# Column attention behind three dilated convolutions: the convolution moved from the rows into the columns, in 32x32 tiles of TensorE

## The edit

q, k and v of an image all stay in SBUF (v with a border of zeros), x is loaded in slabs of 5 rows through a ring of four, and no padded copy of v goes to HBM. The columns stage works in 10 batches of 16 image columns (4 column groups g times 4 neighbours j). Convolution (27 taps), scores and attention are matmuls with K = 32 and M = 32 and 160 moving columns, on the 16 tiles of the array. The softmax's sum comes from the exponential's accumulator, GpSimd multiplies by its reciprocal, and VectorE turns the probabilities in 32x32 blocks. Attended values are stored by channel, so that the projection reads them without a turn: one stage is 8 rows of one half of the output channels, 12 matmuls with K = 32 and M = 128. From the fourth image on, four such stages follow each batch's attention; three images are again left for the end. The body of each image is written out without inner loops. Lengths: 768 matmuls an image for q, k and v; 80 + 432 + 240 a batch for scores, convolution and attention; 48 a batch for four projection stages.

```diff
-    vpad = nc.dram_tensor("v_padded", [B, IC, HP, WP], F32, kind="Internal").ap()
-    att = nc.dram_tensor("attended", [ND * B * W, H, IC], F32, kind="Internal").ap()
+    att = nc.dram_tensor("attended", [IC, ND * B * PIX], F32, kind="Internal").ap()
...
+            def load_slab(b, n):
+                i = n % RING
+                sp.wait_ge(slab_done, b * SLABS + (n + 1))
+                sp.dma_start(ring[:, i, PAD:PAD + KT * R5 * W].rearrange("p (t n) -> p t n", t=KT),
+                             x_rows[b, :, :, n * (R5 * W):(n + 1) * (R5 * W)]).then_inc(xa_in[i], 16)
...
+            def load_tile(k, n):
+                m = n % 2
+                sp.wait_ge(pr_done, k * NST + (8 * (n - 1) if n >= 2 else 0) + 1)
+                for g in range(G):
+                    rows = bass.AP(tensor=att.tensor,
+                                   offset=att.offset + target_of(k) * (3 * PIX) + WG * g * (3 * H) + CH * n,
+                                   ap=[[ND * B * PIX, IC], [3 * H, WG], [1, CH]])
+                    sp.dma_start(zc[IC * g:IC * g + IC, m], rows).then_inc(zc_in[m], 16)
...
+            def normalise(b, t, half):
+                a, z = ((0, H1), (0, H2))[half]
+                for g in range(G):
+                    pool.wait_ge(rden_done, b * (8 * NBAT) + (8 * t + 4 * half + g + 1))
+                    p = prob[:, g, a:z]
+                    pool.tensor_tensor(p, p, rden[:, g, H1 * half:H1 * half + z].unsqueeze(2).to_broadcast([128, z, H]),
+                                       ALU.mult).then_inc(norm_done, 1)
...
+            def scores(b, t, half):
+                pe.sem_inc(begun, 1)
+                qs = (range(H1), range(H1, NN))[half]
+                for a, q in enumerate(qs):
+                    for g in range(G):
+                        for j in range(BATCH):
+                            w = BATCH * t + j
+                            mm = pe.matmul(ps[IC * j:IC * j + IC, X + g, H * a:H * a + H],
+                                           q_img[IC * g:IC * g + IC, w, IC * q:IC * q + IC],
+                                           k_img[IC * g:IC * g + IC, w, :], start=True, stop=True)
+                mm.then_inc(s_done, 1)
+
+            def conv(t):
+                pe.sem_inc(begun, 1)
+                for d in range(ND):
+                    for tap in range(9):
+                        kh, kw = tap // 3, tap % 3
+                        row = PAD + (kh - 1) * DIL[d]
...
+                            for j in range(BATCH):
+                                col = BATCH * t + j + PAD + (kw - 1) * DIL[d]
+                                mm = pe.matmul(ps[IC * j:IC * j + IC, Y + g, H * d:H * d + H],
+                                               wconv[IC * g:IC * g + IC, 9 * d + tap, :],
+                                               v_img[IC * g:IC * g + IC, col, row:row + H],
+                                               start=(tap == 0), stop=(tap == 8))
...
+            def attend(t):
+                pe.sem_inc(begun, 1)
+                m = t % 2
+                for r in range(ND):
+                    for n in range(NN):
+                        for j in range(BATCH):
+                            for g in range(G):
+                                mm = pe.matmul(ps[IC * g:IC * g + IC, Y + j, H * r:H * r + H],
+                                               t_buf[IC * j:IC * j + IC, m, g, r, IC * n:IC * n + IC],
+                                               probT[IC * j:IC * j + IC, m, g, n, :], start=(n == 0), stop=(n == NN - 1))
+                mm.then_inc(att_done, 1)
...
+                for c in range(3):
                     for g in range(G):
...
+                        at0 = 3 * ROWS * u
+                        pixels = zc[IC * g:IC * g + IC, n % 2, :, at0:at0 + 3 * ROWS].rearrange(
+                            "p w (h c) -> p w h c", c=3)[:, :, :, c]
+                        mm = pe.matmul(ps[:, at + g, 0:ROWS * WG], wout[IC * g:IC * g + IC, c, 128 * f:128 * f + 128],
+                                       pixels, start=(c == 0), stop=(c == 2))
+                mm.then_inc(pr_done, 1)
...
+                for t in range(NBAT):
+                    if t + 1 < NBAT:
+                        pe.wait_ge(exp_done, b * (8 * NBAT) + 8 * (t + 1))
+                        if k is not None and t >= 1:
+                            pe.wait_ge(z_added, k * (4 * NST) + 4 * (4 * t - 1) + 4)
+                        scores(b, t + 1, 0)
...
+                        conv(t + 1)
+                        pe.wait_ge(exp_done, b * (8 * NBAT) + 8 * (t + 1) + 4)
+                        scores(b, t + 1, 1)
+                        pe.wait_ge(t_kept, b * (3 * NBAT) + 3 * (t + 2))
...
+                    attend(t)
...
+                        else:
+                            pe.wait_ge(z_added, k * (4 * NST) + 4 * (4 * t + st - 1) + 4)
+                        project(k, 4 * t + st)
...
+            def residual(k, s):
+                i, f, at = s % RING, s % KT, (X, Y)[s % 2]
...
+                for g in range(G):
+                    part = z[:, :, WG * g:WG * g + WG]
+                    dve.scalar_tensor_tensor(
+                        out=part, in0=ps[:, at + g, 0:ROWS * WG].rearrange("p (w h) -> p h w", h=ROWS),
+                        scalar=colbias[:, 6 + f:7 + f], in1=part, op0=ALU.add, op1=ALU.add).then_inc(z_added, 1)
...
+            def exponentials(b, t, half):
+                z = (H1, H2)[half]
+                for g in range(G):
+                    act.wait_ge(max_done, b * (8 * NBAT) + (8 * t + 4 * half + g + 1))
+                    act.wait_ge(pt_done, b * (8 * NBAT) + (8 * t + 4 * half + 4 + g + 1))
+                    for a in range(z):
+                        q = H1 * half + a
+                        ins = act.activation(prob[:, g, a, :], ps[:, X + g, H * a:H * a + H], ACT.Exp,
+                                             bias=nmax[:, g, q:q + 1], accum_out=den[:, g, q:q + 1])
```

More of the change, by code:

```diff
@@ L34, with build @@
 PAD = max(DIL)
[L35 to L42, removed]
-NB = ND * IC
[L44 to L48, removed]
-NPR = 3 * IC + NB + C
[L50 to L55, removed]
-    vpad = nc.dram_tensor("v_padded", [B, IC, HP, WP], F32, kind="Internal").ap()
-    att = nc.dram_tensor("attended", [ND * B * W, H, IC], F32, kind="Internal").ap()
+WV, HV = WG + 2 * PAD, H + 2 * PAD
+NN = H // IC
+EPS = 1e-5
+PIX = H * W
+R5 = 5
+SLABS = H // R5
+RING = 4
+SLAB = 2 * PAD + KT * R5 * W
+UNITS = SLABS // 2
+UQ = 2 * R5 * WG
+UV = 2 * R5 * WV
+BATCH = 4
+NBAT = WG // BATCH
+H1, H2 = 3, 2
+ROWS = 8
+TROWS = 32
+NST = KT * (H // ROWS)
+NTILE = H // TROWS
+STAGE = ROWS * W
+CH = 3 * TROWS
+SLOTST = NST // NBAT
+LEAD = 3
+NB = ND * IC
+NPC = 6 + KT
+NPR = 3 * IC + NB + C
+NP = NPR + NPC
+assert NBAT % 2 == 0 and NST % RING == 0 and RING * STAGE <= RING * SLAB and SLOTST == 4
+def build(nc, x, wqkv_d, wconv_d, wout_d, bn_row, bn_col, alpha, out):
+    att = nc.dram_tensor("attended", [IC, ND * B * PIX], F32, kind="Internal").ap()
     x_rows = x.rearrange("b (t p) h w -> b p t (h w)", p=128)
     out_rows = out.rearrange("b (t p) h w -> b p t (h w)", p=128)
-    v_bands = vpad.rearrange("b c h w -> (b c) (h w)")
     def to_all_partitions(a):
@@ L99, in build @@
         unleak = sb("unleak", [128, 4])
[L102 to L120, removed]
+        leaks = [probT[:, m].rearrange("p g n i -> p (g n i)") for m in (0, 1)]
+        z_ring = [ring[:, i, 0:STAGE] for i in range(RING)]
+        scratch = q_img[:, :, :].rearrange("p w h -> p (w h)")
         prm = scratch[:, 0:4 * NP].rearrange("p (k n) -> p k n", k=4)
         gamma, beta, mean, var = (prm[:, n, :] for n in range(4))
[L123 to L141, removed]
+        pinv, proot, ptmp, pscale, pbias = (scratch[:, (4 + n) * NP:(5 + n) * NP] for n in range(5))
+        ps = ctx.enter_context(nc.psum_tensor("ps", [128, 8, 512], F32))
+        X, Y = 0, 4
         params_in = sem("params_in")
@@ L147, in build @@
         setup_root = sem("setup_root")
[L148 to L155, removed]
-        leak_ready = sem("leak_ready")
[L157 to L165, removed]
+        cleared = sem("cleared")
+        xa_in = [sem(f"xa_in{i}") for i in range(RING)]
+        slab_done = sem("slab_done")
+        leak_ready = sem("leak_ready")
+        kept = sem("kept")
+        k_signed = sem("k_signed")
+        v_ready = sem("v_ready")
         s_done = sem("s_done")
@@ L186, in build, with target_of @@
         z_done = sem("z_done")
[L187 to L209, removed]
+        z_out = [sem(f"z_out{i}") for i in range(RING)]
+        CREDIT = {slab_done: RING, o_kept: 1, z_added: 4, pt_done: 8, att_done: 2, o_out: 64, z_done: 1, pr_done: 1,
+                  **{z: 16 for z in z_out}}
+        WEIGHT_DMAS = 3 + G + G
+        SETUP_STEPS = 15 + KT + 3 + ND + 2 + 2
         block = ctx.enter_context(nc.Block())
+        def target_of(k):
+            return (3 * k) % B
         @block.sync
@@ L229, in _ @@
```

(213 more changed lines are left out.)

624 lines of the change are left out of this document (159 added, 465 removed).

## The computation

```python
B, C, H, W, IC = 8, 256, 160, 160, 32
q, k, v = (prelu(bn(conv1x1(x, w)), alpha) for each of q, k, v)   # 256 -> 32 channels
qr = q.transpose(0, 3, 2, 1).reshape(B * W, H, IC)                 # one problem per image column
kr = k.transpose(0, 3, 1, 2).reshape(B * W, IC, H)
att = softmax(matmul(qr, kr), axis=-1)                             # 160 x 160 per column
branches = []
for w, d in ((d1_w, 1), (d2_w, 3), (d3_w, 5)):
    t = relu(bn(dconv(v, w, d)))                                   # 32 -> 32 channels
    branches.append(matmul(att, t.transpose(0, 3, 1, 2).reshape(B * W, H, IC)))
# the reshape mixes branches and images: the 96 channels of one output image
# are a third of one image's attended values after another
res = concatenate(branches, axis=0).reshape(B, W, H, 3 * IC).transpose(0, 3, 2, 1)
out = prelu(bn(conv1x1(res, o_w)) + x, o_alpha)                    # 96 -> 256 channels
```

## The kernel as it stood

| | |
|---|---|
| median of 3 runs | 5020.3 us |
| profiled execution, span | 5033.7 us |
| PE busy | 4268.1 us, 85%, 64320 records |
| weight loads busy | 3325.5 us, 66% |
| DVE, ACT, POOL busy | 2545.8, 1885.4, 1039.2 us |
| data moved by DMA | 1132.84 MB, mean 225 GB/s |
| chain that ended last | PE 59%, DMA 29%, SP's queue 4%, DVE 3% |

### Profiler output for the unedited kernel

One profiled execution on the slowest core, in us unless ns is written; L12 is line 12 of the kernel. 1 busy time (PEld: TensorE's weight loads), 2 busy tenths in 40 slices (PEclk: granted clock), 3 DMA queues, 4 the chain that ended last, 5 costly groups with the idle time before them and its releaser, 6 DMA issues.

```text
span 5033.7 us, 175705 instructions
## 1 busy us (share of the span) xinstructions
PE 4268.1 (85%) x64320; PEld 3325.5 (66%) x64320; DVE 2545.8 (51%) x5076; ACT 1885.4 (37%) x4165; POOL 1039.2 (21%) x1619
## 2 busy tenths in 40 slices
PE   5789779977997799877997789977999779988777
PEld 4677567766776677666776667766676667765555
DVE  3246225521552177522774247722577217767777
ACT  2233223332332254333543334423444324434444
POOL 0044004400530044201441024400343004410000
PEclk9999999999999999999999999999999999988888
DMA  8933893398239877797777977789677987779999
GB/s 222 244 95 82 230 246 80 90 239 232 75 99 255 218 235 242 226 260 206 241 246 230 258 210 242 245 235 253 209 243 226 258 226 239 244 237 349 357 347 334
DMA packets 781392, 1132.84 MB, mean 225 GB/s; under 512 B 227200, under 2 KB 442848, under 8 KB 781280
## 3 DMA queue, kind: packets, MB, share of 16 engines
q1 hardware_dynamic: 525280, 814.85, 58.0%
q10 hardware_dynamic: 256000, 316.25, 18.7%
HBM read 749.99 MB, written 317.95 MB: 212 GB/s over the span
## 4 chain that ended last, share of the span: by engine, by line
PE 59%; DMA 29%; SPq 4%; DVE 3%; issue 3%; ACT 1%; ACTq 1%; POOL 0%; DVEq 0%; POOLq 0%
DMA win<-v_padded 12%; PE ps L487 11%; DMA v_padded<-vbuf 10%; PE ps L462 10%; PE ps L489 10%; PE pr_banks L512 9%; PE ps L437 5%; DMA xbuf<-x 3%; SPq L248 3%; PE pr_banks L501 3%; DMA out<-t_img 3%; PE ps L470 3%; PE pr_banks L570 3%; PE ps L421 2%; PE pr_banks L437 2%
## 5 line engine op out<-in xcount | busy, mean ns | idle before, releaser
L823 ACT ACTIVATE prob<-ps,nmax 128x160 f32<-128x160 f32 x1600 | 527.0, 396 | 720.0 <-DVE nmax L653 720.0
L487 PE MATMUL ps<-tcol,probT 128*128 128x97 f32 x3200 | 721.0, 307 | 18.9 <-DVE obuf L673 12.9
L634 DVE SCALAR_TENSOR_TENSOR q_img<-ps,colbias,prob 128x160 f32 x320 | 159.4, 498 | 1052.4 <-ACT prob L770 1052.4
L487 PEld LDWEIGHTS ps<-tcol,probT 128*128 128x128 f32 x3200 | 486.6, 190 | 260.2 <-issue 74.5
L437 PE MATMUL ps<-win,wconv 128*32 128x160 f32 x11520 | 456.9, 312 | 229.4 <-DMA win<-v_padded 226.4
L437 PE MATMUL pr_banks<-win,wconv 128*32 128x160 f32 x11520 | 448.7, 309 | 199.6 <-DMA win<-v_padded 199.5
L370 POOL COPY kcol<-k_img 128x128 f32 (+1 forms) x320 | 94.9, 297 | 2523.8 <-ACT t_img L783 2172.2
L489 PE MATMUL ps<-tfirst,probT 128*32 128x97 f32 x12800 | 605.0, 261 | 0.0
L770 ACT ACTIVATE prob<-ps,leakbias,alphas 128x160 f32<-128x160 f32 x960 | 395.3, 481 | 545.2 <-PE ps L425 541.9
L437 PEld LDWEIGHTS ps<-win,wconv 128*32 128x32 f32 x11520 | 388.6, 113 | 296.2 <-issue 280.5
L421 PE MATMUL ps<-xbuf,wqkv 128*32 128x160 f32 x10240 | 434.9, 311 | 164.9 <-DMA xbuf<-x 111.9
(11 more groups left out here) (75 smaller groups left out, 4958.5 us busy)
## 6 DMA issues: line engine op xcount, KB each, us to landing
xbuf<-x SPq DMA_DIRECT2D x520, 640.0 KB, 7.0
win<-v_padded SPq DMA_DIRECT2D x960, 255.0 KB, 4.8
out<-zbuf ACTq DMA_DIRECT2D x200, 640.0 KB, 4.1
attended<-obuf ACTq DMA_DIRECT2D x960, 80.0 KB
t_img<-x SPq DMA_DIRECT2D x120, 640.0 KB, 8.7
out<-t_img ACTq DMA_DIRECT2D x120, 640.0 KB, 7.6
tfirst<-tcol SPq DMA_DIRECT2D x1280, 48.0 KB, 2.6
win<-attended SPq DMA_DIRECT2D x200, 240.0 KB, 3.9
```

What stands on the lines that cost most here:

```text
L487: pe.matmul(pv_ps[:, cols], probT[:, m, NQ + q, :], tcol[:, m, NHB - 1, :], start=True, stop=False)
L823: act.activation(prob[:, m, q], s_ps[n][:, H * a:H * a + H], ACT.Exp, bias=nmax[:, m, q:q + 1]).then_inc(exp_done, 1)
```

## Forecast, written ahead of the run

TensorE was taken to bound the columns, loads and stores the rows. Three images of 340 us, five of 460, three closing projections of 210 and 20 of setup gave about 3970; 180 for stalls made 4150 us, range 3600 to 4900.

## On the chip

Slower: a run takes 18.5% more time than it did.

The change made the kernel slower: 5963.5 us median of 4 runs (5948.6 to 5967.4), against 5025.7 us before; the ratio is 1.1845, 95% interval [1.1798, 1.1892]. The profiled execution spans 5959.1 us. The forecast was 4150 us with a range of 3600 to 4900.

What follows compares the result with a forecast made beforehand.

Steps and rivals of the forecast that it cites:

- Rows load x alone, 90 us an image against about 230.: Rows stage: without the padded store and window loads, only x is loaded, 26.2 MB; with evictions 90 us an image.
- Sixteen tiles could come to a quarter, 9 ns. I take 14 ns, since straight-line code must also be fetched.: Columns stage: each of 1504 TensorE records a batch takes 14 ns, 21 us a batch, 25 with waits for evictions.
- four tiles that stream at 35 ns: Old kernel's column tiles: 72 records of 160 columns in 2.49 us, the starting point for the new tiles' pace.
- eight weight loads within 0.16 us: Old kernel's columns: eight weight loads fit into 0.16 us, taken to show that issue is faster than the tiles' streaming.
- The break-even it gave, 26 ns: Columns stage: the pace per TensorE record at which the change's gain and loss were said to cancel.
- The rival: Columns: small matmuls keep 35 ns a record, 32 us more a batch, about 6500 us; chance of slower 0.15.
- 180 us for stalls: Whole kernel: an allowance added to the summed terms of about 3970 us, giving 4150 us.
- Some 12 us a batch of the projection stay exposed.: Columns with projection: stages alternate between TensorE and VectorE, 3.7 us each; 12 us a batch exposed, 370 us an image.
- Three closing projections of 210: End of the kernel: three last projections of 210 us each, 62 MB an image at 348 GB/s, stores read in 384-byte pieces.

## Review

### Why the prediction was wrong

The main cause: TensorE's program for the columns became straight-line code, 3008 instructions for each batch of scores, convolution and attention, and it is fetched in blocks of 256 instructions, one about every 3.5 us in the most regular stretches and every 3.7 us at the median. This made the columns of an image 469 us long instead of 229 without projection and 637 instead of 339 with it. With the convolution and the attention issued from short loops, same tiles and same number of matmuls, the kernel took 4596.4 us instead of 5963.5. So 1367 us go with the fetch of written-out code, more than the whole loss of 938 us. (The loops leave out part of the products, since every pass repeats the same ones; number and shape of the matmuls are kept.)

- "Rows load x alone, 90 us an image against about 230." Right, with 81 us; counted to the end of the last convolution the rows took 261 us before.
- "Sixteen tiles could come to a quarter, 9 ns. I take 14 ns, since straight-line code must also be fetched." This is the step that failed. The pace came to 27 ns and more, 3.47 to 3.7 us for each 128 records. TensorE itself kept to the 14 ns: at full clock it passes a block of 128 records in 1.8 us. What the forecast left without a price is the wait for the next block, which is no part of a record's pace and lasts until 3.47 us are over. The forecast rested on four tiles that stream at 35 ns and on eight weight loads within 0.16 us. Both were read from code in loops, where hardly anything has to be fetched: the kernel before moved only 101 packets of instructions in its whole span, the changed one 1113. And the eight loads were the first of 32 that took 0.98 us together, 31 ns each. How fast the engine takes what it already has says nothing of how fast new code arrives.
- The size of the miss. At 27 ns the batch needs 1504 x 27 ns = 41 us instead of 21. By the forecast's own numbers that makes the kernel slower: 80 batches of 1504 records are 120 us for each ns, so 4150 us become 5700; the measured time is 5963.5. The break-even it gave, 26 ns, was reckoned wrongly: from 4150 to 5020 us are 870 us, 7 ns, so it lies at 21 ns, and the safety margin was little more than half of what it seemed. (Reckoned the same way, 35 ns come to 6680 us.)
- The rival, "the small matmuls keep the old pace, 35 ns, 6500 us", had the sign right and the reason wrong. It put the cost in the array. With half of the moving columns in most of the convolution and attention, code written out as before, the time stayed at 5939.1 us; in a loop the same tiles took 16 ns a record at full clock, branches included.
- A smaller part is left with the fetch mostly out of the way: 4596 us are still 446 above the forecast. Columns without projection took 303 us an image against 250 expected, with projection 464 against 370, the end 683 against 630; rows gave back 9 us an image; and 180 us for stalls were already in the forecast. In the columns part of it is the pace: a record in the loops cost 16 ns at full clock and 24 ns at the low one, not 14, and the clock was low for part of the time (granted clock 0.94 and 0.87 in these columns).
- "Some 12 us a batch of the projection stay exposed." 637 - 469 us over ten batches is 17 us, and 16 with the loops, so this term was low by itself. "Three closing projections of 210": they took 686 us together, 229 each, in the changed kernel, and the same with the loops; they moved 269 GB/s, against 348 in the kernel before. What slowed them was not tried.
- The granted clock fell from 0.95 to 0.97 in the windows of before to 0.61 and 0.67 in the columns after. It is not what made the written-out columns slow: the packets of code came 3.69 us apart at the full clock and 3.75 us apart at the low one, and a block at the low clock passed in 3.25 us, before the next was there. Once the code is at hand the clock does count: a pass of 96 records over 160 columns took 1.56 us at the full level and 2.27 us at the low one.

The Trainium skill, in "Runtime: NRT & Kernel Launch", section "Instruction fetch mechanics", says that TensorE has 128 KiB of instruction memory, refilled in 16 KiB blocks, and that the fetch is mostly hidden under the issue of instructions. The traces agree on the block, 128 + 128 records of one 16 KB packet. They do not agree that it is hidden: here a block lasts TensorE 1.8 us at full clock and the next takes 3.5. The section also says that a taken branch to code outside a window of two blocks has to fetch it again, and gives this as a reason why kernels prefer full unrolling. Here a body of 36 KB, over two blocks, was branched back to without a packet, and the unrolled form cost 1367 us more than loops.

### What to carry to other kernels

Before unrolling a program of small instructions, count them: here a block of 256 needed 3.5 us to arrive, 14 ns for each instruction, so 27 ns for each weight load and matmul. If the engine would take less, the fetch is the bound, and an idle TensorE between stretches of exactly 128 records, released by "issue", is its sign. Keep such work in loops; a body of 576 instructions stayed on the engine, and after its first pass ran without a gap. Add the time of a loop to that of the code still fetched around it, for in these runs at most one block was fetched while a loop turned. A rate read from a looped kernel does not hold for the same instructions written out. And when two kernels take the same time, compare their granted clocks before concluding that the difference between them is free.

### What the runs showed of the hardware

- Blocks of code arrive one at a time, 3.5 to 3.7 us apart on otherwise idle transfer engines, while the packet itself takes about 1.1 us (1113 packets, 1.3% of 16 engines' 5959 us). In an image with projection, while attended values were stored and loaded, up to 7.3 us passed between two blocks of one convolution.
- In regular stretches a packet started 1.1 us after TensorE had entered a block, and TensorE entered the next one 2.4 us later, with full clock; with the low clock throughout (half of the columns, code written out) it was 1.1 to 1.3 and 2.2 to 3.0 us. During the 13.4 us of a convolution in a short loop, behind its first pass, none or one packet came in each of the 80 batches (30 and 50 of them), where written-out code drew one every 3.5 to 3.7 us.
- Sixteen 32x32 tiles, in a loop and at full clock, took 864 records of 160 moving columns in 14.1 us and of 80 columns in 11.5 us, 16 and 13 ns each with the branches; at the low clock those of 80 columns took 14.5 us. Four 128x32 tiles with 160 columns took 35 ns a record in the kernel before.
- The repeated passes of a loop over one and the same body drew no instruction packets of their own: 6.0 blocks a batch fewer with the convolution in a short loop, 9.0 with the attention in one as well, 4.5 with the convolution in a loop of 576 instructions.
